# Cross attention: the whole softmax denominator is added on GpSimd, and its matmuls move into the next step

## What was changed

For steps 0 to 14 GpSimd adds all twelve tiles of P, and SUM is one pair of matmuls on `acc`, which TensorE does as the first job of group 0 of the step after (behind that group's scores), still in J0. Step 15 keeps its two pairs at its own end. GpSimd's first add of a step waits, as before, until SUM of the step before has read `acc`. The turning on GpSimd is split: in group 0 the sine product now stands ahead of the last tile's add. ScalarE's sixth exponential no longer waits for SUM.

```diff
--- before.py
+++ after.py
@@ -48,6 +48,8 @@
     more = b + 1 < B
     out = []
     if g == 0:
+        if n:
+            out += [("SUM", n - 1)]
         if n + 1 < STEPS:
             out += [("K", n + 1, 1), ("K", n + 1, 2)]
         if p == 0:
@@ -135,8 +137,8 @@
                 for u in phase_maxima(n, g).get(i, []):
                     whole(("MAX", n + 1, u))
             ks = phase_jobs(n, g)
-            jobs(ks, ks[0] if g and ks else None)
-        job(("SUM", n), 0)
+            jobs(ks, ks[0] if ks and (g or n) else None)
+    job(("SUM", STEPS - 1), 0)
     jobs([("WO", STEPS - 1, i) for i in range(2)], None)
     return content, index, turn, bank, count
 
@@ -402,11 +404,11 @@
                         mm = pe.transpose(out[:, t * 128:(t + 1) * 128], fw_raw[i][:, col:col + 128], ident[:, :])
                 elif kind == "SUM":
                     wait(pe, add_done, KT * (k[1] + 1))
-                    for h in range(2):
-                        pe.matmul(out[64 * h:64 * h + 64, :], ones[:, 0:64], acc[:, h * 512:(h + 1) * 512], start=True, stop=False)
-                    for h in range(2):
-                        last = prob[(KT * k[1] + KT - 1) % NP]
-                        mm = pe.matmul(out[64 * h:64 * h + 64, :], ones[:, 0:64], last[:, h * 512:(h + 1) * 512], start=False, stop=True)
+                    parts = [acc, prob[(KT * k[1] + KT - 1) % NP]][:1 + (k[1] == STEPS - 1)]
+                    for i, part in enumerate(parts):
+                        for h in range(2):
+                            mm = pe.matmul(out[64 * h:64 * h + 64, :], ones[:, 0:64], part[:, h * 512:(h + 1) * 512],
+                                           start=i == 0, stop=i == len(parts) - 1)
                 mm.then_inc(job_ready, 1)
 
             def maximum(n, u):
@@ -473,7 +475,7 @@
                         job(k)
                     for i in range(GT):
                         values(n, GT * g + i)
-                job(("SUM", n))
+            job(("SUM", STEPS - 1))
             for i in range(2):
                 job(("WO", STEPS - 1, i))
 
@@ -521,8 +523,6 @@
                 wait(act, t_ready, t + 1)
                 wait(act, pv_done, t - NP + 1)
                 wait(act, add_done, t - NP + 1)
-                if n and kt == NP - 1:
-                    wait_ready(act, ("SUM", n - 1))
                 nc.scalar.activation(prob[t % NP], ring[TURN["T", n, kt] % 3][:, :], ACT.Exp).then_inc(exp_done, 1)
 
             def take_out(n):
@@ -616,6 +616,8 @@
 
             def job(k):
                 kind, src, done = k[0], J[BANK[k]], job_done[BANK[k]]
+                if kind == "SUM":
+                    return
                 if kind == "LN":
                     _, b, grp, i = k
                     col = NC if grp == 0 else (grp - 1) * NQ
@@ -800,9 +802,11 @@
                 else:
                     pool.tensor_tensor(wol[:, :, :], wo_raw, woh[:, :, :].bitcast(F32), ALU.subtract).then_inc(w_done, 1)
 
-            def turn(n, i):
+            def turn_sin(n, i):
                 wait(pool, rot_done[i], 64 * (n + 1))
                 pool.tensor_tensor(rot[i], rot[i], sin_s[:, i * NQ:(i + 1) * NQ], ALU.mult).then_inc(sin_done[i], 1)
+
+            def turn_low(n, i):
                 hi, lo = (t[n % 2][:, i * NQ:(i + 1) * NQ] for t in (kh, kl))
                 wait(pool, k_hi[i], n + 1)
                 pool.tensor_tensor(kcos[i], kcos[i], rot[i], ALU.add).then_inc(k_full[i], 1)
@@ -811,7 +815,8 @@
 
             def add(n, kt):
                 t = KT * n + kt
-                if kt in (0, KT - 1):
+                end = KT - 1 - (n == STEPS - 1)
+                if not 0 < kt <= end:
                     return
                 wait(pool, exp_done, t + 1)
                 if kt == 1:
@@ -820,7 +825,7 @@
                     pool.tensor_tensor(acc[:, :], prob[(t - 1) % NP], prob[t % NP], ALU.add).then_inc(add_done, 2)
                 else:
                     wait(pool, add_done, t)
-                    pool.tensor_tensor(acc[:, :], acc[:, :], prob[t % NP], ALU.add).then_inc(add_done, 2 if kt == KT - 2 else 1)
+                    pool.tensor_tensor(acc[:, :], acc[:, :], prob[t % NP], ALU.add).then_inc(add_done, KT - end if kt == end else 1)
 
             def over_blocks(out, a, i, which):
                 pool.tensor_tensor(out.rearrange("p (n k) -> p n k", k=BLK), a.rearrange("p (n k) -> p n k", k=BLK),
@@ -839,16 +844,22 @@
                     split_w(2)
                     split_w(3)
                 if k[0] == "TURN":
-                    turn(k[1], k[2])
+                    turn_sin(k[1], k[2])
+                    turn_low(k[1], k[2])
             NORM_AT = {(0, 1): 1, (0, 2): 0, (1, 0): 2}
             for n in range(STEPS):
                 b, p = divmod(n, PAIRS)
                 for g in range(GROUPS):
+                    turns = [k[1:] for k in phase_jobs(n, g) if k[0] == "K" and k[2] < 2]
                     for i in range(GT):
+                        if g == 0 and i == GT - 1:
+                            for k in turns:
+                                turn_sin(*k)
                         add(n, GT * g + i)
-                    for k in phase_jobs(n, g):
-                        if k[0] == "K" and k[2] < 2:
-                            turn(k[1], k[2])
+                    for k in turns:
+                        if g:
+                            turn_sin(*k)
+                        turn_low(*k)
                     if b + 1 < B and (p, g) in NORM_AT:
                         norm(b + 1, NORM_AT[p, g])
                     if (n, g) in W_SCALE:
```

## What the kernel has to compute

```python
# four batches; x: 512 x 256 tokens (the latents), ctx: 1024 x 256; 8 heads of 64
xn = layer_norm(ctx, gamma_x, beta_x)
ln = layer_norm(layernorm(x), gamma_l, beta_l)
q = (ln @ Wq) * 64 ** -0.5
k_x, v_x = split(xn @ Wkv)          # 1024 keys, k_x is turned by rope
k_l, v_l = split(ln @ Wkv)          # 512 keys more
k = concatenate([rope(k_x), k_l]); v = concatenate([v_x, v_l])   # 1536 keys
attn = softmax(q @ k.T)             # per head
x = x + (attn @ v) @ Wo
x = x + ffn(layernorm(x))           # quantised gate, up and down products
```

## Where the time went without the edit

| | |
|---|---|
| time, median of 3 runs | 991.69 us (989.35 to 991.92) |
| the profiled execution | 992.02 us, span 990.2 us, granted TensorE clock 0.931 |
| TensorE matmuls (PE) | 816.3 us busy, 82% |
| VectorE (DVE) | 725.7 us, 73% |
| GpSimd (POOL) | 615.7 us, 62% |
| ScalarE (ACT) | 480.7 us, 49% |

### One profiled run, no edit

The page is one execution under the profiler, slowest core; times in us unless marked ns, Lnnn a source line. Parts: engine busy times, 40 slices in busy tenths (PEclk is TensorE's granted clock), DMA queues, the critical chain, the costliest instruction groups (busy, mean ns, idle before and its releaser), DMA issues. The chain is left out here.

```text
span 990.2 us, 12959 instructions
## 1 busy us (share of the span) xinstructions
PE 816.3 (82%) x4747; PEld 530.0 (54%) x4747; DVE 725.7 (73%) x910; ACT 480.7 (49%) x679; POOL 615.7 (62%) x374
## 2 busy tenths in 40 slices
PE   2679989999999979999997999998979489910178
PEld 1456555555665545665554565564644368700178
DVE  4464866985777797677679787989873664799976
ACT  5334455644355555445455554444344153964650
POOL 3528786876878686787886675986978100335600
PEclk9779999999999999999999999999999689965589
DMA  7010000001000000100000002000100000000001
GB/s 257 24 52 12 23 1 22 12 11 54 12 17 6 22 1 23 44 21 12 12 19 4 22 7 80 12 12 11 43 1 1 0 1 1 1 0 0 0 22 65
DMA packets 19389, 23.18 MB, mean 23 GB/s; under 512 B 3584, under 2 KB 13952, under 8 KB 19328
## 3 DMA queue, kind: packets, MB, share of 16 engines
q1 hardware_dynamic: 19328, 22.36, 7.8%
HBM read 11.87 MB, written 2.10 MB: 14 GB/s over the span
## 5 line engine op out<-in xcount | busy, mean ns | idle before, releaser
L664 DVE TENSOR_REDUCE mx<-ring 128x2 f32<-128x1024 f32 x192 | 229.3, 1222 | 117.5 <-PE ring L421 116.9
L823 POOL TENSOR_TENSOR acc<-acc,prob 128x1024 f32<-128x1024 f32 x96 | 230.7, 2403 | 20.4 <-ACT prob L526 8.1
L526 ACT ACTIVATE prob<-ring 128x1024 f32<-128x1024 f32 x128 | 127.7, 1026 | 131.3 <-PE ring L442 130.9
L454 PE MATMUL O<-prob,vals 128*64 128x512 f32 x512 | 119.6, 598 | 0.0
L823 POOL TENSOR_TENSOR acc<-acc,xs 128x1024 f32<-128x1024 f32 x48 | 114.9, 2394 | 7.2 <-POOL acc L823 2.7
L442 PE MATMUL ring<-qh,kh 64*128 64x512 f32 x384 | 91.3, 470 | 12.7 <-DVE mx L664 8.8
L421 PE MATMUL ring<-kh,qh 64*128 64x512 f32 x384 | 79.8, 436 | 23.8 <-DVE kh L656 18.4
L808 POOL TENSOR_TENSOR kcos<-kcos,rot 128x512 f32<-128x512 f32 x32 | 42.9, 1342 | 72.5 <-DVE kh L656 72.5
L442 PEld LDWEIGHTS ring<-qh,kh 64*128 64x128 f32 x384 | 36.8, 187 | 81.7 <-issue 38.9
L805 POOL TENSOR_TENSOR rot<-rot,cs 128x512 f32<-128x512 f32 x32 | 43.0, 1344 | 58.0 <-DMA rot<-kraw 58.0
L442 PE MATMUL ring<-qh,kl 64*128 64x512 f32 x384 | 77.7, 399 | 0.0
(11 more groups left out here) (235 smaller groups left out, 1992.4 us busy)
## 6 DMA issues: line engine op xcount, KB each, us to landing
rot<-kraw SPq DMA_DIRECT2D x128, 64.0 KB, 2.0
toks<-in_ctx SPq DMA_DIRECT2D x8, 512.0 KB, 4.6
out<-xs SPq DMA_DIRECT2D x8, 256.0 KB, 2.1
xs<-in_x SPq DMA_DIRECT2D x1, 1536.0 KB, 14.0
vals<-in_L_xattn_Wkv SPq DMA_DIRECT2D x2, 512.0 KB, 7.3
toks<-in_L_ffn_w_gate SPq DMA_DIRECT2D x1, 768.0 KB, 5.0
toks<-in_L_ffn_w_up SPq DMA_DIRECT2D x1, 768.0 KB, 6.5
cs<-in_L_ffn_w_down SPq DMA_DIRECT2D x1, 768.0 KB, 4.4
```

The lines of the kernel that those rows point to most:

```text
L454: mm = pe.matmul(O[64 * h:64 * h + 64, :], vals[p // 2][:, kt, p % 2 * 128 + 64 * h:][:, 0:64], prob[t % NP][:, h * 512:(h + 1) * 512], st ...
L526: nc.scalar.activation(prob[t % NP], ring[TURN["T", n, kt] % 3][:, :], ACT.Exp).then_inc(exp_done, 1)
L664: dve.tensor_reduce(mx[:, :, qt, c], M[:, :].rearrange("p (h k) -> p h k", h=2), AX.X, ALU.max).then_inc(max_done, 1)
L823: pool.tensor_tensor(acc[:, :], acc[:, :], prob[t % NP], ALU.add).then_inc(add_done, 2 if kt == KT - 2 else 1)
```

## Expected

The prediction took TensorE as pacing the attention steps (busy 594 of 640 us) and summed 991.7 - 12.9 - 6 + 3 = 975.8, about 976 us, between 969 and 983 in 8 of 10 cases.

## On the chip

The kernel now needs 3.6% more time.

The kernel after took 1026.15 us (median of 4 runs, 1025.73 to 1026.98), the kernel before beside it 990.9 us: a ratio of 1.0356, 95% interval 1.0343 to 1.0369. The forecast was 976 us.

A forecast was written before the change was run, and what follows sets the result against it.

The forecast's parts named there:

- The gain on TensorE: In the attention steps, fifteen of sixteen sums lose their second pair of fp32 matmuls, 0.86 us each: 12.9 us off.
- The gain of the place: At step ends, SUM moved into the next step's group 0 finds bank J0 long free: 6 us gained.
- The cost of the add: On GpSimd, each step's 2.38 us add falls mostly into a 1.86 us DMA wait; 3 us added in all.
- The strongest way to the other side: GpSimd has no room: each 2.4 us add delays turned K and maxima, 36 us less 19 gained, 1009 us; slower 0.04.

## Review

### Why the prediction was wrong

**The main cause.** The kernel became slower because GpSimd's twelfth add of a step, which reads and writes SBUF for 2.4 us, falls where VectorE writes its eight small SBUF blocks (`down`) and holds them up. A block that an add caught at its start took 2.3 to 2.4 us instead of 0.25, the blocks took 101.8 us instead of 60.5 in the attention steps, VectorE handed over `down` and the turned K late, and TensorE waited for both. Without the twelfth add the kernel took 988.65 us, with it 1026.15: 37.5 us for one add per step. With three small operations of the same total length in its place it took 990.41. With the add kept and the blocks moved to ScalarE it took 999.97, while the same move in the kernel before changed nothing (990.57). So about 26 of the 37.5 us go through the blocks; through what the other 11 go was not isolated.

The Trainium skill, page "SBUF — State Buffer", section "Who interferes with whom", describes this: VectorE and GpSimd share a pair of SBUF ports; a `tensor_scalar` that runs in a 2-port mode and a GpSimd instruction exclude each other for the whole of the first one's length, an operation with two SBUF inputs collides with GpSimd's reads, and a reduction on VectorE never does. The traces agree for the adds, though no run shows in which mode a block is written: one held block ended at 293.22, 0.06 us behind the end of the add; VectorE's product of the step's output with the reciprocal (`osum`), with two SBUF inputs, grew from 1.01 to 2.00 us in the mean; the maxima, which are reductions, stayed at 1222 ns. They do not agree for GpSimd operations that touch hardly any data: 70 blocks that lay wholly inside a power of 1.03 us on 128x4 elements took 0.24 to 0.27 us each, so there GpSimd did not exclude VectorE for its whole length, and the measurement decides.

**The gain on TensorE: about right.** The forecast took 12.9 us for fifteen pairs of matmuls at 0.86 us. Two kernels differ in the pair, both with SUM in the next step and eleven tiles added: with two pairs and ScalarE waiting for SUM 1004.61 us, with one pair and no such wait 988.65. The 16 us hold the pairs and ScalarE's wait together; TensorE's busy time in the attention steps fell by 10.5 us (619.59 to 609.07), at a granted clock of 0.97 in both.

**The gain of the place, 6 us: wrong in sign.** The forecast had SUM gain 6 us in the next step, where its bank J0 is long free. The waits for that bank did go, 4.7 and 5.5 us. But with SUM moved and the turning split, and the sums otherwise as before, the kernel took 1004.61 us, 14 us more than before. The forecast looked at the moved job and not at what moves with it: GpSimd's adds of the next step begin later, and the sine product in front of the last add of group 0 put this add beside VectorE's `osum` product, which then took 2.73 instead of 0.69 us just ahead of the sum of K. With the turning put back in one piece behind that add it was 995.65 us; the `osum` product then mostly met the sine product and took 1.8 us.

**The cost of the add, 3 us: the step that failed.** It measured 37.5 us. It was priced as GpSimd's own time: an add of 2.38 us laid into a wait of 1.86 us ahead of the turned K. That reckoning was nearly right for GpSimd, as the small operations of the same length cost 1.8 us. What was missed is that GpSimd's idle time there was time in which VectorE could work on SBUF undisturbed. VectorE, busy 497.37 us of the 640 from 100 to 740 us before, more than GpSimd with 492.18, had no term in this cost. The profile before held the sign: the 64x64 blocks had a mean of 0.55 to 0.64 us with a median of 0.25 and single ones of 2.4 us, the length of an add: the eleventh tile's add already met them, and 21 of 112 took more than 1 us. After it was 44 of 113.

**The strongest way to the other side** was given as GpSimd having no room, 1009 us. The direction was right, the mechanism was not: TensorE waited for VectorE, and the same time spent on GpSimd without the data cost 1.8 us. It also left out the clock. TensorE's idle time in the attention steps grew by 28.6 us, and by the estimate from the busy times about 20 us came from matmuls at the lower clock behind the waits (about half of it without the twelfth add too, where the mean granted clock was 0.97): with 0.90 and 2.48 us of waiting in one step's start, the granted clock went from 1.00 to 0.55 in the 5 us behind them, and its mean over the attention steps from 0.99 to 0.95. The Trainium skill, page "TensorE: Matmul & The Clock Gate", section "What's actually happening", says that the gate knows two levels, 1.2 and 2.4 GHz, and halves the clock after idling; the trace agrees with 0.43 us from pass to pass instead of 0.23.

The sum as measured: 990.2 before, + 14.4 for SUM's later place (about 9 of it the split turning), - 16.0 for the second pair and ScalarE's wait, + 37.5 for the twelfth add = 1026.1 us. The terms are differences between successive kernels, so they add up by their making; the 14.4 and the 16.0 rest on a kernel whose four runs lay between 1000.51 and 1013.40 us.

### What to carry to other kernels

Before work is moved onto GpSimd, look up in VectorE's timeline what it does in that window: in this kernel idle time on GpSimd was not free where VectorE worked from SBUF to SBUF, and a row of eight small VectorE operations was hit hardest, as between two adds only one of them passed. A mean that is well above the median of the same shape (0.64 against 0.25 us) marked the collision here in the profile before the change. If TensorE sets the pace, add to each new wait the time behind it at the lower clock, here by estimate about 20 us beside 29 us of idleness.

### What the runs showed of the hardware that was not expected

- A busy GpSimd does not hold VectorE by being busy: beside its powers on 128x4 elements, 1.03 us each, 70 small blocks kept 0.24 to 0.27 us, and with them in place of the twelfth add the blocks had means of 0.59 and 0.62 us; the add of 128x1024 brought the means to 0.95 us.
- A VectorE operation with only one of its two inputs in SBUF passed beside the adds: its product of K with the cosines (`kcos`), with one input in PSUM and one in SBUF, took 0.69 us in all of the 14 cases that overlapped an add after, while the `osum` product, with both inputs in SBUF, took 2.3 to 2.8 us in 9 of the 13 that did.
- Between two adds back to back VectorE got through one block of 0.24 us before it was held again: eight blocks took 7.42 us beside two adds of 2.4 us, the end of a third and a sine product, 3.40 us beside one add, and 1.51 us ahead of the first step, where no add is near.
- The clock need not fall within the wait: behind the one of 2.48 us the first matmul was already slow (0.79 us), while in the kernel before the matmul behind a wait of 3.06 us (it ended at 128.81 us) took 0.49 us and the granted clock was 1.00 up to 130 us and 0.66 from 130 to 135 us.
